# A later turn of each stage's fields and a clearing in parts, in a pairwise-interaction kernel with an MLP

**Profile.** How to read it: one execution, slowest core, us unless ns; L and a number is a source line. 1 busy time by engine, 2 the same in 40 slices (tenths; PEclk the granted TensorE clock), 3 DMA queues, 4 the chain that set the end, 5 groups by cost and what they waited for, 6 DMA issues and landing times.

```text
span 212.0 us, 4425 instructions
## 1 busy us (share of the span) xinstructions
PE 203.3 (96%) x1290; PEld 100.7 (47%) x1290; DVE 170.1 (80%) x180; ACT 150.6 (71%) x1093; POOL 152.0 (72%) x216
## 2 busy tenths in 40 slices
PE   6979999969999999999999999999999999999994
PEld 5444442324344435546264456546346635654483
DVE  1899547766797897898988988999988998898143
ACT  2136521210589976899999999999999986999310
POOL 5777777777777777777778877987798988386000
PEclk9999999999999999999999999999999999999999
DMA  3999611115151615352211481101200100000000
GB/s 122 267 287 382 227 29 25 29 25 168 24 179 25 210 32 156 95 171 94 55 27 28 126 271 28 32 2 21 50 8 0 29 0 2 3 0 2 0 0 0
DMA packets 9599, 17.13 MB, mean 81 GB/s; under 512 B 3194, under 2 KB 3834, under 8 KB 9576
## 3 DMA queue, kind: packets, MB, share of 16 engines
q1 hardware_dynamic: 5974, 13.18, 20.3%
q0 software_dynamic: 3328, 3.41, 8.1%
q10 hardware_dynamic: 274, 0.27, 0.4%
HBM read 15.80 MB, written 0.00 MB: 75 GB/s over the span
## 4 chain that ended last, share of the span: by engine, by line
PE 67%; POOL 22%; issue 7%; DMA 2%; DVE 0%; DVEq 0%
PE slot L730 21%; PE slot L721 21%; POOL kept L463 15%; PE z_ps L752 11%; PE slot L771 7%; POOL gathered L463 4%; PE slot L821 3%; POOL early L463 3%; PE f_ps L708 2%; DMA early<-tbl,ids_sb 1%; PE slot L737 1%; DMA ids_sb<-ids 1%; PE f_ps L782 0%; POOL early L455 0%; DVE slot L667 0%
## 5 line engine op out<-in xcount | busy, mean ns | idle before, releaser
L624 DVE TENSOR_TENSOR prod<-slot,e_pair 128x1024 f32<-128x1024 f32 x68 | 80.3, 1217 | 17.7 <-PE slot L721 17.6
L525 ACT ACTIVATE prod<-prod 128x64 f32<-128x64 f32 x352 | 84.3, 248 | 13.4 <-DVE prod L619 13.4
L721 PE MATMUL slot<-e_pair,k_sb 64*128 64x512 f32 x272 | 68.7, 614 | 0.1
L525 ACT ACTIVATION_READ_ACCUMULATOR prod<-prod 128x1 f32 x352 | 68.4, 194 | 0.0
L730 PE MATMUL slot<-k_sb,e_pair 64*128 64x256 f32 x416 | 52.4, 386 | 0.0
L486 POOL TENSOR_TENSOR k_sb<-k_sb 128x512 f32<-128x512 f32 (+4 forms) x75 | 45.6, 608 | 8.2 <-DVE k_sb L619 3.4
L730 PEld LDWEIGHTS slot<-k_sb,e_pair 64*128 64x128 f32 x416 | 38.6, 186 | 22.8 <-DVE prod L624 8.9
L463 POOL DMA_INDIRECT gathered<-tbl,ids_sb x40 | 38.9, 972 | 13.1 <-issue 11.3
L525 ACT ACTIVATE early<-early 128x64 f32<-128x64 f32 x176 | 42.2, 248 | 1.4 <-DVE early L619 1.4
L463 POOL DMA_INDIRECT kept<-tbl,ids_sb x32 | 31.1, 972 | 9.8 <-issue 9.8
L463 POOL DMA_INDIRECT early<-tbl,ids_sb x32 | 30.3, 946 | 9.6 <-issue 9.6
(11 more groups left out here) (58 smaller groups left out, 141.0 us busy)
## 6 DMA issues: line engine op xcount, KB each, us to landing
early<-tbl SPq DMA_DIRECT2D x6, 240.0 KB
e_diag<-e_pair SPq DMA_DIRECT2D x8, 128.0 KB
early<-w SPq DMA_DIRECT2D x1, 1024.0 KB, 5.8
k_sb<-k_pairs SPq DMA_DIRECT2D x1, 960.0 KB
k_sb<-k_pairs SPq DMA_DIRECT2D x1, 896.0 KB, 5.6
k_sb<-k_pairs SPq DMA_DIRECT2D x1, 832.0 KB
k_sb<-k_pairs SPq DMA_DIRECT2D x2, 384.0 KB, 9.7
k_sb<-k_pairs SPq DMA_DIRECT2D x1, 768.0 KB, 4.4
```

The lines of the kernel that those rows point to most:

```text
L525: last = nc.scalar.activation(rows[:, c, j, p, :], rows[:, c, j, p, :], ACT.Copy, accum_out=wide_rows(l, g, 2 * q + j, c, p)[:, 0:1])
L624: nc.vector.tensor_tensor(to.rearrange("p (f b) -> p f b", f=2), ps[:].rearrange("p (f b) -> p f b", f=2), other, ALU.mult).then_inc(mults ...
L721: last = nc.tensor.matmul(ps[:, f * B:(f + 1) * B], k_sb[rows, n, :], e_pair[rows, l, :], start=True, stop=True)
```

**Old kernel.**

| | before |
|---|---|
| time, median of 3 | 213.46 us |
| the profiled execution's own time | 213.78 us |
| its span | 212.0 us |
| TensorE (PE) busy | 203.3 us, 96% |
| VectorE (DVE) busy | 170.1 us, 80% |
| ScalarE (ACT) busy | 150.6 us, 71% |
| GpSimd (POOL) busy | 152.0 us, 72% |
| chain that ended last | PE 67%, POOL 22%, issue 7%, DMA 2% |
| TensorE idle before it turns stage 8 (at 66.49 us) | 0.26 us |
| GpSimd clears z_shared (at 54.54 us) | 0.54 us |
| granted clock | 1.00 in all stretches up to 200 us |

**Reference program.**

```python
e = stack([tbl_f[ids[:, f]] for f in range(32)], axis=1)     # 512 x 32 x 64
ROW, COL = triu_indices(32, k=1)                             # 496 pairs
kp = einsum('bpj,ipj->bpi', e[:, ROW], L0_rec_kernel)
z = sum(kp * e[:, COL], axis=-1)                             # 512 x 496
h = maximum(concatenate([z, dense_ctx], axis=1) @ W_top1 + b_top1, 0)
h = maximum(h @ W_top2 + b_top2, 0)
y = h @ W_top3
```

**Patch.** The plan of the products is another one from stage 2 on: in stages 2 to 8 the next stage's fields are turned one to three products later, and the kinds of the wide products are dealt anew (33 s, 15 g and 4 v before; 32 s, 14 g and 6 v after). The shared chunk is cleared in eight parts, each behind one gather of stage 7, and not in one piece ahead of stage 8's gathers. ScalarE's and GpSimd's first wide sums wait for all eight.

```diff
-PLAN = ("f", "fb", "fbb", "bfdbb", "bfbbb", "bbfbbb", "bsbfbbs", "sbsbdfbbb", "sbbbsbfbb", "bssbsbsfbb",
-        "bgsbgsfbbbb", "sbgbsdssbfbbs", "bbbsgbggssfbb", "sbsggbsgbfbsbs", "bbbbsgbsvgsfvbg", "vdbbbsbbssgsgvgs")
+PLAN = ("f", "fb", "bbf", "bbdfb", "bbbfb", "bbbbfb", "bbbbssf", "bbbssdbbf", "bbbsbsfbb", "sbbssbsfbb",
+        "bbsgsgfbbbb", "sbbsdsbgfsbbs", "bbgbsgsgbbsfb", "bbsgssbbgfbssg", "bbbbvsvbbgvfgss", "bdsbbgbbsvvgsgvs")
 
 QUARTERS = 4
-QUARTERS_BEFORE = (0, 0, 0, 0, 0, 0, 0, 2, 10, 22, 29, 39, 56, 72, 85, 104)
+CLEARED = P // 2
+QUARTERS_BEFORE = (0, 0, 0, 0, 0, 0, 0, 1, 10, 19, 29, 39, 55, 73, 85, 104)
...
                 if l in kept_in:
-                    if l == WIDE_LATE_K[0]:
+                    if l == WIDE_K[-1]:
 
                         pool.wait_ge(one_hots_used, n_small)
-                        nc.gpsimd.memset(z_shared_flat, 0.0).then_inc(z_shared_cleared, 1)
...
                     ).then_inc(landed, 16)
+                    if l == WIDE_K[-1]:
+
+                        nc.gpsimd.memset(z_shared_flat[:, CLEARED * piece:CLEARED * (piece + 1)],
+                                         0.0).then_inc(z_shared_cleared, 1)
...
-                    pool.wait_ge(z_shared_cleared, 1)
+                    pool.wait_ge(z_shared_cleared, 2 * BT)
...
-                    act.wait_ge(z_shared_cleared, 1)
+                    act.wait_ge(z_shared_cleared, 2 * BT)
```

**Forecast.** The prediction took TensorE to bound the kernel and summed 213.46 - 1.87 (waits removed) + 1.8 (new idle) - 0.9 (switches) + 0.4 (end) = 212.9 us, range 212.0 to 214.1.

**Outcome.** Run time went up by 0.6%.

The changed kernel takes 215.03 us, the median of 17 runs (213.85 to 215.89), against 213.61 us for 17 runs of the kernel before (213.39 to 214.25). The ratio is 1.006, with a 95% interval of 1.0041 to 1.0079: it is slower. By means the times are 214.98 and 213.70 us, 1.28 us apart. The prediction was 212.9 us.

The account below looks back on a forecast made before the run.

Parts of the forecast that it names:

- The bound: From 66.5 to 187.6 us the chain of waits is TensorE work without a gap, so TensorE bounds the kernel.
- the 1.61 us wait: TensorE's idle time ahead of stage 6's transposes, while its gathers are under way; claimed to go entirely.
- 1.87 us: Idle claimed removed from TensorE: 1.61 us ahead of stage 6 and 0.26 us ahead of stage 8.
- The waits removed and added: TensorE at stages 2, 3, 6 and 8: 1.8 us of new idle against 1.87 us removed, about even.
- its two new waits: TensorE waiting for copied fields: 0.95 us at stage 2's blocks, 0.85 us at stage 3's first block.
- The switches: Sums and transposes side by side five times, not twice: three TensorE switches saved, 0.2 to 0.35 us each, 0.9 together.
- counter-case: Switches save nothing; longer product runs fill three PSUM slots, adding 0.4 us stalls: 214.2 us; slower given 0.22.
- The end: VectorE makes 12 reductions of 0.604 us, not 8; the transposes of z_rows wait about 0.4 us more.
- The clearing by parts: Frees some 0.4 us of GpSimd ahead of stage 8's gathers, which no longer bind.

**Why the prediction was wrong.**

**The main cause.** The mean time grew by 1.28 us (from 213.70 to 214.98; the medians by 1.42), in two parts. (1) In about half of the executions TensorE's clock falls to 1.2 GHz, in the profiled one from 12.9 to 16.3 us, and one group of one-hot products takes 5.33 us instead of 3.65. The mean clock shows such a fall in both kernels: in 9 of 17 executions of the changed one and in 20 of 44 of the old one. The old one hardly pays for it (213.55 against 213.41 us), because TensorE there idled 1.61 us at 44.5 us until stage 6's gathers had landed, and an execution that came there late only waited less. The change removed that wait, and with it the slack: the changed kernel takes 215.61 us with the slow clock and 214.27 without. Nine of 17 times 1.34 us is 0.71 us on the mean. (2) At full clock the changed kernel still takes 214.27 us, 0.57 more than the old one's mean. In a pair of profiled executions at full clock it was 0.13 us behind at the first product of h1, the first layer of the MLP (and 0.22 us behind already ahead of everything that the change touches), and lost 0.53 us from there on, where TensorE's transposes wait for twelve reductions of VectorE and not eight. With TensorE's early gap filled by four unused products, the changed kernel took 214.26 us and in none of five executions more than 214.56, while the same filling left the old one at 213.46. With three unused products ahead of stage 2's transposes the old kernel stayed at 213.41 us at full clock, its wait shrunk to 0.31 us.

**The bound.** That from 66.5 us on TensorE alone sets the end was right: both chains are TensorE's work from there on. What failed is that the 1.61 us wait was taken off at its full length, as if all executions reached it at the same moment. It was read from one execution at full clock. In an execution with the slow clock TensorE comes there about 1.3 us later (it turned stage 2 1.29 us later in the changed kernel's profiled execution), so that removing the wait gives back little. Even at full clock 1.87 us was too much: the execution that it was read from took 213.78 us, 0.3 above the 213.46 that the sum starts from. Stage 8, whose gathers hold up the old kernel last, was turned at 66.49 us in it, and at 66.23 and 66.30 in the two other profiled executions of the old order (213.50 and 213.58 us).

**The waits removed and added.** The prediction set 1.8 us of new idle (both blocks of stage 2 stand ahead of stage 3's one-hot products and wait for copied fields; so does stage 3's first block) against 1.87 us removed. The first of its two new waits, 0.95 us, is 0.89 by the rows that it names. Measured: 0.91 and 0.72 us, 1.63 together. With stages 2 and 3 of the changed kernel ordered as before, both waits went and it took 212.69 us at full clock, 1.58 less. That these waits appear was right, and their size nearly; and no gather of stages 6 to 8 holds TensorE up any more, as forecast.

**The switches.** The prediction took 0.9 us off, because sums and transposes stand side by side more often and TensorE changes over less. This step failed, and it is the largest part of the miss at full clock. Runs of products between sums, transposes and one-hots fell from 31 to 28, as forecast. But by the starts of TensorE's rows, the time of the 124 products beyond 0.86 us each is 11.1 us before and 11.4 us after: 0.3 us more and not 0.9 less. The runs of up to five products, most of which cost 0.2 to 0.37 us over, came down from 29 to 24 and from 9.0 us to 8.1. The longer ones went up from two to four and from 2.1 us to 3.3. The longest, eight products of stage 7 without sums between them (62.34 to 70.38 us), costs 1.16 us over. VectorE starts a product every 1.13 us there, TensorE has three PSUM slots, and its weight loads wait until VectorE gives one back:

```profile
66.92 1.21 DVE L623 TENSOR_TENSOR early<-slot,kept 128x1024 f32<-128x1024 f32 x1
68.05 1.21 DVE L623 TENSOR_TENSOR prod<-slot,kept 128x1024 f32<-128x1024 f32 x1
...
68.19 0.30 PEld L725 LDWEIGHTS slot<-e_pair,k_sb 64*128 64x128 f32 x4 [0.92 <-DVE early L623]
69.32 0.30 PEld L725 LDWEIGHTS slot<-e_pair,k_sb 64*128 64x128 f32 x4 [0.83 <-DVE prod L623]
```

What fewer short runs gave back, longer runs took. This was the prediction's own counter-case, 214.2 us with 0.4 us of stalls and nothing saved, and it was given too little weight: at full clock the changed kernel took 214.27.

**The end.** The prediction counted twelve reductions by VectorE instead of eight and 0.4 us more wait. Right in kind, a little small: 7.20 us of reductions against 4.83, 0.36 us idle, and 0.53 us by the rows. With the last two stages of the changed kernel ordered as before, VectorE made eight reductions, the idle time went, and it took 213.72 us at full clock, 0.55 less.

**The clearing by parts.** It was to free 0.4 us of GpSimd ahead of stage 8's gathers. Stage 8's first gather was issued at 54.95 and not 55.24 us, 0.29 us earlier, but 0.13 of that was there ahead of the clearing (a gather of stage 7 at 44.71 and not 44.84 us), so that the clearing gave 0.16 us. It is off the path: TensorE turned stage 8 at 70.38 us in that execution.

**The clock.** The granted clock was 1.00 up to 200 us in the one execution that the prediction had, and no term was made for it. It cost 0.71 us on the mean. The Trainium skill, page "TensorE: Matmul & The Clock Gate", section "What's actually happening", says that the clock is set by how busy TensorE has been recently, and that this watch does not start anew with a kernel, so that the point of change varies between executions. The runs here agree: the low stretch began at about 12.9 us in two profiled executions and at 12.0 in a third, the clock fell in 9 of 17 executions of one program, and it fell in none of 15 with the gap filled.

**What to carry to other kernels.**

A wait that ends with something steady, such as a chain of gathers, also takes up the delays of all that runs before it. Taking it away gives back its length only in executions that would have come there in time: with stages 2 and 3 ordered as before, the changed kernel was 0.72 us faster than the old one at full clock (212.69 against 213.41) and 0.28 us slower at the lower one (213.83 against 213.55). So look at several executions, with the clock of each, before counting a wait as gain. Put more work ahead of a wait only if that work is itself ready: here it waited 1.63 us for copied fields and gave most of the gain back. A count of changeovers saved has to be set against the length of the runs that it makes, with the slower engine's pace and the number of slots.

**What the runs showed of the hardware.**

Of 61 executions of the two kernels, whose profiled executions have TensorE idle for 1.8 us at 10 to 11.8 us, 29 show a mean clock of 0.991 or 0.992. In each of the three profiled executions with such a mean, of the changed kernel and two versions of it, the clock stood at 0.50 in the stretches from 13 to 15 us. The three also had TensorE idle for 0.26 to 0.39 us at about 7 us, waiting for a table; the three at full clock with the gap unfilled show no such idle. That is a coincidence of six traces, and whether it decides was not tried. Four products of 256 columns in the idle time at 10 us kept all of 15 executions at 0.998 or above, one with 0.56 us of idle at about 7 us among them. GpSimd's clearing of 128x64 elements took 0.17 us and fitted into the 0.30 us between two gathers, at 0.03 us more per gather (1.28 from one to the next, not 1.25).
